# Five x buffers, the forget product in the determinant's buffer, and B times x in three real products

## The chip, the cores and the metric

The kernel runs on one core of a Trainium2 chip. The metric is the device time of one execution in microseconds (us). The core's engines are TensorE (PE; its weight loads are PEld), VectorE (DVE), ScalarE (ACT), GpSimd (POOL) and SyncE (SP). Each runs its own list of instructions in order, and semaphores hold an instruction until others have done their part.

## The reference, cut to what matters

The input is x of shape (16, 128, 128, 128): batch, H, W and 128 channels, of which 64 are real and 64 imaginary parts (C = 128, H in the kernel's shapes = 64).

```python
# x_ri = layer-norm of x over channels
forget_gate = sigmoid(x_ri @ Wf + bf + 2.0)
input_gate  = sigmoid(x_ri @ Wi + bi)
delta = softplus(x_ri @ Wd + bd) * 0.1
A_f, B_f = fft2 of the padded 7x7 taps            # one complex number per (h, w, channel)
mag = sqrt(Ar**2 + Ai**2 + 1e-08)
scale = 0.95 * sigmoid(mag) / (mag + 1e-08)       # Ar, Ai are multiplied by scale
Bx_r = Br * x_r - Bi_ * x_i
Bx_i = Br * x_i + Bi_ * x_r
inp  = delta * input_gate * Bx                    # real and imaginary parts
for 16 steps:                                     # h starts at 0
    h_r, h_i = fg_r * (Ar*h_r - Ai*h_i) + inp_r, fg_i * (Ar*h_i + Ai*h_r) + inp_i
x = x + h
# then, over all tokens: layer-norm, W, batch-norm, y = sigmoid(wx_t + y @ V.T) along t, x + y
```

The sixteen steps are linear in h, so per element they are a 2x2 matrix applied sixteen times. The kernel sums the series in closed form from the matrix's trace and determinant, doubling the power level by level.

## The kernel before

Phase 1 walks over the 128 values of h. One "row" is 128 values of w on the partitions by 16 batches of 128 channels, so a full tile is 128x2048 and a tile of one complex half is 128x1024. A row passes through a software pipeline: in iteration r the engines work on row r (loading, mean and variance, normalising), r-1 (transposes, gates, magnitudes), r-2 (B times x, A times the input, trace, determinant, levels) and r-3 (the last levels, the products with x, the second layer-norm). Which row's step stands where in an engine's list is fixed in the text of the function `row(r, m)` that each engine has. Rows 0 to 11 are written out, rows 12 to 119 are a loop of twelve rows per pass (a "jump" is the way back to its start), the rest is written out again. Phase 2 is the recurrence over 16384 tokens; it begins when all rows are done.

The names that matter here:

- X holds rows of x, in four buffers (`x_row`). SP loads a row once the row four back was stored and its second layer-norm was taken (`lnx_ready`). The result is added into X by accumulating DMAs that POOL issues: first from PAS (`prod_a`), then from VVS (`inp_vec`).
- B times x (L743, L759 and the two products at L838, L842 on DVE): PAS = x times (Br, Br), PBuf (`prod_b`) = x with its halves crossed times (-Bi, Bi), each in two 128x1024 pieces per row. TensorE adds the two through an identity matrix into PSUM (`add_up`), and DVE multiplies the sum from PSUM with the gates.
- FPROD (`forget_prod`, L493) is the product of the two forget gates, made by POOL; times a coefficient it becomes the determinant DT1 (`det1`, L462). POOL also makes TR1 (`trace1`, L452) and HS2 - DT2 (L490).
- K1, HS1, HS2, HS4, NN and KK are steps of the levels on DVE. L766 is the level-1 step on HS2, L755 the K1 step ahead of it. The printed names of some tiles are those of a buffer that they share: `half` is HS1, HS2 or HS4, `det` a determinant or KK, `trace` a trace, `mag` the magnitude or its square.
- coef holds the spectral numbers of a row. DVE finishes them with coef3 (L752); ScalarE then reads the next row's sums out of PSUM into coef, msq and raw (L637 to L639); mag2 (L770) is the squared magnitude made from msq.
- moments() and `bn_stats` (L792 to L802, L859 to L866) take means and variances; the power -0.5 of the variances runs on POOL (L487, L499).
- `bank_free` makes TensorE wait until the reader of a PSUM bank is done.

Of the kernel before, what the change touches and what calls it, by code (L numbers as in the profile page):

```python
# [8 lines left out]
ALU = mybir.AluOpType  # L9
# [17 lines left out]
def metaformer(nc, x, gate_w, gate_b, taps, dft, ident_in, ffn_w, ffn_v, gamma, beta, out):  # L27
# [17 lines left out]
    with ExitStack() as whole:  # L45
# [13 lines left out]
        with ExitStack() as ctx:  # L59
# [17 lines left out]
            FSUM, FPROD, TR1, DT1, HS1, DT2, TR2, TR4, HS2, DT4, HS4, NN, K1 = [  # L77
                sb(n, [P, NB, H]) for n in ("forget_sum", "forget_prod", "trace1", "det1", "half1", "det2", "trace2",
                                            "trace4", "half2", "det4", "half4", "n_coef", "k1_coef")]
            KK = DT4  # L80
# [16 lines left out]
            bias_all = sb("bias_all", [P, 3 * C])  # L97
            w_last = sb("gate_w_last", [P, 3 * C])
# [53 lines left out]
            norm1_ready = sem("norm1_ready")  # L152
# [4 lines left out]
            scalar_coef = sem("scalar_coef")  # L157
# [6 lines left out]
            trace1_half_sq = sem("trace1_half_sq")  # L164
# [12 lines left out]
            xn3 = sem("xn3")  # L177
            xn_0 = sem("xn_0")
# [8 lines left out]
            LAST_DEPTH = 3  # L187
# [3 lines left out]
            def rows(eng, row):  # L191

                for r in range(1 * 12):
                    row(r, r % 12)
                with eng.Fori(1, ROWS // 12) as i:
                    for m in range(12):
                        row(12 * i + m, m)
                for r in range(ROWS // 12 * 12, ROWS + LAST_DEPTH):
                    row(r, r % 12)
# [19 lines left out]
            def _(sp):  # L219
# [8 lines left out]
                def row(r, m):  # L228
                    if on(r):
                        if from_row(r, 1):  # L230
                            sp.wait_ge(coef_sums, r)
                            sp.sem_inc(sync_step, 1)
                        if from_row(r, 4):
                            sp.wait_ge(lnx_ready, 2 * (r - 4) + 2)
                            sp.sem_inc(sync_step, 1)
                        if from_row(r, 4):
                            sp.wait_ge(x1_stored, 16 * (r - 3))
                            sp.sem_inc(sync_step, 1)
                        for b in (0, HB):
                            sp.dma_start(X[m % 4][:, b:b + HB, :],  # L240
                                         x_rows[bass.ds(r, 1), :, b:b + HB].rearrange("o w b c -> w (o b) c")).then_inc(x_loaded, 16)
                        sp.dma_start(E[:, :], dft[bass.ds(r, 1)].rearrange("o k w -> k (o w)")).then_inc(dft_loaded, 16)
                    if on(r - 3):
                        sp.wait_ge(x1_ready0, 16 * (r - 2))
                        sp.sem_inc(sync_step, 1)
                        sp.wait_ge(x1_ready1, 16 * (r - 2))
                        sp.sem_inc(sync_step, 1)
                        sp.dma_start(x1_rows[bass.ds((r - 3), 1)].rearrange("o w b c -> w (o b) c"), X[(m - 3) % 4][:, :, :]).then_inc(x1_stored, 16)
                        sp.wait_ge(norm2_ready, r - 2)
                        sp.sem_inc(sync_step, 1)  # L250
                        for i, src in enumerate((rstd2, nmr2)):
                            sp.dma_start(norm_rows[i, bass.ds((r - 3), 1)].rearrange("o w b -> w (o b)"), src[:, :]).then_inc(norm_stored, 16)
# [6 lines left out]
            def _(pe):  # L259
# [7 lines left out]
                TURN_READERS = [(coef_raw, 1, 0, 0), (xnt0, 1, 0, 0), (xnt_ready_1, 3, 0, 0), (xnt_ready_1, 3, 1, 0), (xnt_ready_1, 3, 2, 0)]  # L267
                GATE_READERS = [(gate_read_1, 9, 2, 1), (gate_read_1, 9, 4, 1), (gate_read_1, 9, 3, 1), (gate_read_1, 9, 6, 1), (gate_read_1, 9, 5, 1), (gate_read_1, 9, 7, 1), (gate_read_1, 9, 8, 1), (gate_read_2, 2, 1, 1), (gate_read0, 1, 0, 0), (gate_read_2, 2, 0, 1), (gate_read_1, 9, 0, 0), (gate_read_1, 9, 1, 0)]
                ADD_READERS = [(inp_ready, 4, 3, 2), (fah_ready_2, 2, 1, 2), (fah_ready_3, 2, 1, 2), (fah_ready_3, 2, 0, 2), (inp_ready, 4, 0, 1), (inp_ready, 4, 1, 1), (scalar_coef, 2, 0, 2), (scalar_coef, 2, 1, 2), (inp_ready, 4, 2, 1), (fah_ready_2, 2, 0, 1)]
# [37 lines left out]
                def row(r, m):  # L307
                    if on(r):
                        bank_free(TURN_READERS, 1, 0, r)
                        pe.wait_ge(dft_loaded, 16 * (r + 1))  # L310
                        nc.tensor.matmul(psT[:, :, :].rearrange("p a b -> p (a b)")[:, 0:5 * H], E[:, :], taps_sb[:, :], start=True, stop=True).then_inc(coef_sums, 1)
                    if on(r - 1):
                        bank_free(GATE_READERS, 4, 0, r)
                        for b in range(4):
                            last = nc.tensor.matmul(psG[:, 0, b * C:(b + 1) * C], XNT[:, 12 + b, :], wg[:, 2 * C:3 * C], start=True, stop=True)
                        last.then_inc(gate_sums_1, 1)
                        bank_free(GATE_READERS, 4, 1, r)
                        for b in range(4):
                            last = nc.tensor.matmul(psG[:, 1, b * C:(b + 1) * C], XNT[:, 8 + b, :], wg[:, 0 * C:1 * C], start=True, stop=True)
                        last  # L320
                        bank_free(GATE_READERS, 4, 2, r)
                        for b in range(4):
                            last = nc.tensor.matmul(psG[:, 2, b * C:(b + 1) * C], XNT[:, 4 + b, :], wg[:, 0 * C:1 * C], start=True, stop=True)
                        last.then_inc(gate_sums_1, 1)
                    if on(r - 2):
                        bank_free(ADD_READERS, 2, 0, r)
                        add_up(0, 2, PAS[(m - 2) % 2], PBuf).then_inc(bx_sums2, 1)
                    if on(r - 1):
                        bank_free(GATE_READERS, 4, 3, r)
                        for b in range(4):  # L330
                            last = nc.tensor.matmul(psG[:, 3, b * C:(b + 1) * C], XNT[:, 4 + b, :], wg[:, 2 * C:3 * C], start=True, stop=True)
                        last
                        bank_free(GATE_READERS, 4, 4, r)
                        for b in range(4):
                            last = nc.tensor.matmul(psG[:, 0, b * C:(b + 1) * C], XNT[:, 4 + b, :], wg[:, 1 * C:2 * C], start=True, stop=True)
                        last.then_inc(gate_sums_1, 1)
                        bank_free(GATE_READERS, 4, 5, r)
                        for b in range(4):
                            last = nc.tensor.matmul(psG[:, 1, b * C:(b + 1) * C], XNT[:, 8 + b, :], wg[:, 2 * C:3 * C], start=True, stop=True)
                        last.then_inc(gate_sums_1, 1)  # L340
                    if on(r - 2):
                        bank_free(ADD_READERS, 2, 1, r)
# [12 lines left out]
                    if on(r - 1):
                        bank_free(GATE_READERS, 4, 7, r)
                        for b in range(4):
                            last = nc.tensor.matmul(psG[:, 3, b * C:(b + 1) * C], XNT[:, 8 + b, :], wg[:, 1 * C:2 * C], start=True, stop=True)
                        last
                    if on(r - 3):  # L360
                        pe.wait_ge(lnx_ready, 2 * (r - 3) + 1)
# [1046 lines left out]
```

## Time and profile before

| what | value |
|---|---|
| median of 3 runs | 7217.87 us (7214.93 to 7221.66) |
| the profiled execution | 7215.73 us, span 7213.9 us |
| DVE busy | 6494.4 us, 90% |
| PE busy | 6157.3 us, 85% |
| ACT busy | 5854.8 us, 81% |
| POOL busy | 3388.2 us, 47% |

The profile is one execution. The busy shares are means over two phases with different limits: phase 1 runs to about 5740 us, phase 2 takes the rest. So the sections below read phase 1 by itself: the busy time in a stretch, then one instruction that occurs once per row, then the timeline of single engines.

### The profile page before, as it was taken

Reading aid. Unit: us, or ns where it says so; the run is one execution under the profiler, and the core shown is the slowest. Engines: PE = TensorE matmul, PEld = TensorE weight load, DVE = VectorE, ACT = ScalarE, POOL = GpSimd, SP = SyncE. Lnnn points to the kernel's source line nnn. Section 1 sums busy time; section 2 is a strip of 40 time slices with the busy share of each in tenths; the row PEclk is TensorE's granted clock in tenths of the full one; section 3 lists DMA queues with packets and bytes.
Section 4 is the critical chain, followed back from the end, with each engine's and each line's share of the span. In section 5 each row is a group of like instructions: output and inputs, shape, how many; then the busy total and the mean of one; then the engine's idle time right before and its main releaser. Section 6 shows DMA issues by size and latency. Waiting matters only on the chain. (4 is left out here: it accounts for less than half of the span.)

```text
span 7213.9 us, 114284 instructions
## 1 busy us (share of the span) xinstructions
PE 6157.3 (85%) x32270; PEld 4453.6 (62%) x32270; DVE 6494.4 (90%) x14183; ACT 5854.8 (81%) x11639; POOL 3388.2 (47%) x1925
## 2 busy tenths in 40 slices
PE   6888888888888888888888888888888689999997
PEld 4555555555555555555555555555555478888886
DVE  7999999999999999999999999999999856666664
ACT  7999989989989989989989889889999555555553
POOL 4666656656556555656656656655666300000000
PEclk9999999999999999999999999999999899999998
DMA  6778778777778777878778777778778568888886
GB/s 131 172 169 172 171 163 172 173 165 168 171 162 173 172 161 172 171 162 172 171 161 172 174 163 171 169 162 172 171 170 172 131 158 201 202 202 202 202 201 136
DMA packets 1067129, 1232.34 MB, mean 171 GB/s; under 512 B 86608, under 2 KB 902736, under 8 KB 1033808
## 3 DMA queue, kind: packets, MB, share of 16 engines
q0 software_dynamic: 165888, 671.16, 49.0%
q1 hardware_dynamic: 900688, 554.81, 29.0%
q8 instruction: 225, 3.69, 0.2%
q14 instruction: 328, 2.69, 0.1%
HBM read 284.13 MB, written 270.53 MB: 77 GB/s over the span
## 5 line engine op out<-in xcount | busy, mean ns | idle before, releaser
L283 PE MATMUL ps_add<-prod_a,ident 128*128 128x512 f32 x2048 | 1277.3, 710 | 874.2 <-DVE prod_b L879 620.9
L283 PE MATMUL ps_add<-prod_b,ident 128*128 128x512 f32 x2048 | 1183.5, 663 | 0.0
L283 PEld LDWEIGHTS ps_add<-prod_a,ident 128*128 128x128 f32 x2048 | 384.4, 220 | 1130.6 <-issue 809.0
L1226 ACT ACTIVATE y_t<-ps_z,vec 128x256 f32<-128x256 f32 x1056 | 500.4, 474 | 455.8 <-PE ps_z L1160 455.8
L283 PEld LDWEIGHTS ps_add<-prod_b,ident 128*128 128x128 f32 x2048 | 447.9, 219 | 607.6 <-issue 607.6
L1303 DVE TENSOR_TENSOR out_half<-x_block,ps_out 128x512 f32<-128x512 f32 x512 | 351.7, 688 | 484.7 <-PE ps_out L1128 477.0
L452 POOL TENSOR_TENSOR trace<-forget_sum,coef 128x1024 f32<-128x1024 f32 x128 | 415.2, 3244 | 457.4 <-DVE k_coef L755 457.4
L1132 PE MATMUL ps_z<-ln_t,ws_t 128*128 128x256 f32 x2112 | 628.0, 379 | 1.4 <-ACT ln_t L1205 1.4
L1160 PE MATMUL ps_z<-y_t,v_t 128*128 128x256 f32 x2104 | 627.5, 380 | 0.0
L1290 DVE TENSOR_SCALAR ln_block<-x_block,norm 128x128 f32<-128x128 f32 x2112 | 578.2, 344 | 13.9 <-DMA x_block<-x_dram 9.8
L487 POOL TENSOR_TENSOR rstd_x<-var,minus_half 128x16 f32<-128x16 f32 x128 | 508.8, 3975 | 76.4 <-DVE var L728 76.2
L619 ACT ACTIVATE ln_x<-x_row,nmr_x,rstd_x 128x128 f32<-128x128 f32 x1024 | 408.0, 481 | 153.4 <-DVE nmr_x L884 153.4
L499 POOL TENSOR_TENSOR rstd_x<-var,minus_half 128x16 f32<-128x16 f32 x128 | 482.5, 3769 | 81.9 <-DVE var L728 81.9
L456 POOL DMA_DIRECT2D x_row<-prod_a x128 | 111.8, 873 | 816.8 <-DVE prod_a L780 802.8
L1132 PEld LDWEIGHTS ps_z<-ln_t,ws_t 128*128 128x128 f32 x2112 | 401.1, 190 | 56.0 <-ACT ln_t L1205 1.9
L1205 ACT ACTIVATE ln_t<-ps_in 128x512 f32<-128x512 f32 x528 | 301.3, 596 | 147.1 <-PE ps_in L1119 139.1
L630 ACT ACTIVATE ln_x<-x_row,nmr_x,rstd_x 128x128 f32<-128x128 f32 x1024 | 406.5, 480 | 0.0
L490 POOL TENSOR_TENSOR half<-half,det 128x1024 f32<-128x1024 f32 x128 | 379.4, 2964 | 39.8 <-ACT half L578 39.8
L462 POOL TENSOR_TENSOR det<-forget_prod,coef 128x1024 f32<-128x1024 f32 x128 | 345.5, 2699 | 0.0
L1160 PEld LDWEIGHTS ps_z<-y_t,v_t 128*128 128x128 f32 x2104 | 335.4, 191 | 11.8
L1119 PE MATMUL ps_in<-ident,ln_block 128*128 128x128 f32 x2112 | 298.4, 275 | 8.8 <-DVE ln_block L1290 8.4
L493 POOL TENSOR_TENSOR forget_prod<-forget 128x1024 f32<-128x1024 f32 x128 | 301.5, 2356 | 7.3 <-ACT forget L587 7.2
(228 smaller groups left out, 18466.7 us busy)
## 6 DMA issues: line engine op xcount, KB each, us to landing
x_block<-x_dram SPq DMA_DIRECT2D x264, 512.0 KB, 5.9
x_row<-in_x_dram SPq DMA_DIRECT2D x256, 512.0 KB, 5.4
soft<-soft_relu POOLq DMA_DIRECT2D x128, 1024.0 KB, 7.1
x_row<-prod_a POOLq DMA_DIRECT2D x256, 512.0 KB, 5.8
x_row<-inp_vec POOLq DMA_DIRECT2D x256, 512.0 KB, 6.1
x_dram<-x_row SPq DMA_DIRECT2D x128, 1024.0 KB, 5.1
out_dram<-out_half SPq DMA_DIRECT2D x1024, 128.0 KB, 3.1
forget_sum<-forget POOLq DMA_DIRECT2D x128, 512.0 KB, 4.6
```

The source lines that it names most:

```text
L283: last = nc.tensor.matmul(psA[bank][:, :, :], ident[:, :], four(t, g), start=t is terms[0], stop=t is terms[-1])
L452: TT(TR1[:, :, :], FSUM[:, :, :], coef[(m - 2) % 2][:, 0, :].unsqueeze(1).broadcast_to([P, NB, H]), ALU.mult).then_inc(trace1_ready, 1)
L487: TT(rstd1[:, :], moment[0][5][:, :], minus_half[:, :], ALU.pow).then_inc(root1_ready, 1)
L490: TT(HS2[:, :, :], HS2[:, :, :], DT2[:, :, :], ALU.subtract).then_inc(e2_ready, 1)
L499: TT(rstd2[:, :], moment[1][5][:, :], minus_half[:, :], ALU.pow).then_inc(root2_ready, 1)
L619: last = nc.scalar.activation(LNX[:, b, 0:C], X[(m - 3) % 4][:, b, :], ACT.Identity, bias=nmr2[:, b:b + 1], scale=rstd2[:, b:b + 1])
L630: last = nc.scalar.activation(LNX[:, b, 0:C], X[(m - 3) % 4][:, b, :], ACT.Identity, bias=nmr2[:, b:b + 1], scale=rstd2[:, b:b + 1])
L1132: nc.tensor.matmul(psZ[g][t % 2][:, 0:HALF], ws_t[:, :], LNT[n_slot % 2][:, chunks(g), t, :], start=True, stop=False)
L1160: nc.tensor.matmul(psZ[g][t % 2][:, 0:HALF], v_t[:, :], rhs, start=False, stop=True).then_inc(z_ready[g], 1)
L1226: nc.scalar.activation(Y[slot % 2][:, chunks(g), t, :], psZ[g][t % 2][:, 0:HALF].rearrange("p (j b) -> p j b", b=NB), ACT.Sigmoid, bias=ve ...
L1290: last = V.tensor_scalar(LN[slot % 2][:, j, :], XT[slot % 4][:, j, :], NORM[slot % 2][:, j:j + 1], NORM[slot % 2][:, TILES + j:TILES + j + ...
L1303: TT(o, XT[slot % 4][:, 4 * g:4 * g + 4, :], psO[g % 2][:, :, :], ALU.add).then_inc(added, 1)
```

## The change

- X has five buffers. SP's load waits only for the store of the row five back, and the store and the gram product run four rows behind instead of three (LAST_DEPTH).
- FPROD is the same memory as DT1, so POOL's determinant product works in place. The forget product now waits until DVE has read DT1 for the last time (`level1`).
- B times x takes three real products. The taps are combined beforehand, so that TensorE's x_r + x_i (`add_split`) times one coefficient (`coef[4]`), made by DVE from PSUM as a half-width PBuf, is shared by both parts; PAS is the crossed x times `coef[5:7]`; TensorE adds PAS and the shared part spread over both halves (`add_shared`). The two 128x1024 products L743 and L759 are gone, two products of 128x512 from PSUM come, and TensorE has four more terms per row.
- `bias_all` and `gate_w_last` share memory with SP and RL.
- Every engine's row is written in another order, and the loop is ten rows long.

```diff
-            X = [sb(f"x_row{i}", [P, NB, C]) for i in range(4)]
+            X = [sb(f"x_row{i}", [P, NB, C]) for i in range(5)]
+            FPROD = DT1
-            LAST_DEPTH = 3
+            LAST_DEPTH = 4
-                for r in range(1 * 12):
-                    row(r, r % 12)
-                with eng.Fori(1, ROWS // 12) as i:
-                    for m in range(12):
-                        row(12 * i + m, m)
+                for r in range(1 * 10):
+                    row(r, r % 10)
+                with eng.Fori(1, ROWS // 10) as i:
+                    for m in range(10):
+                        row(10 * i + m, m)
...
-                        if from_row(r, 4):
-                            sp.wait_ge(lnx_ready, 2 * (r - 4) + 2)
...
+                        add_split(0, 0, XN).then_inc(x_sums0, 1)
...
+                        pe.wait_ge(b_cross0, r - 1)
+                        add_shared(1, 0, PAS[(m - 2) % 2], PBuf).then_inc(bx_sums, 1)
...
-                        TT(full(PBuf, 0), crossed(XN, 0), cf2(coef[(m - 2) % 2], 5, False), M).then_inc(b_cross, 1)
-                        TT(full(PAS[(m - 1) % 2], 0), full(XN, 0), cf2(coef[(m - 1) % 2], 4, True), M)
+                        TT(full(PAS[(m - 1) % 2], 0), crossed(XN, 0), cf2(coef[(m - 1) % 2], 5, False), M)
+                        TT(halves(PBuf, 0)[:, :, 0:H], psA[0][:, :, :].rearrange("p a b -> p (a b)").rearrange("p (b c) -> p b c", c=H),
+                           coef[(m - 1) % 2][:, 4, :].unsqueeze(1).broadcast_to([P, HB, H]), M).then_inc(b_cross0, 1)
...
+                            pool.wait_ge(level1, 4 * (r - 2) + 3)
+                        TT(FPROD[:, :, :], FGS[(m - 1) % 2][:, 0, :, :], FGS[(m - 1) % 2][:, 1, :, :], ALU.mult).then_inc(forget_prod_ready, 1)
```

```python
                def add_split(bank, h, buf):
                    for k in range(2):
                        last = nc.tensor.matmul(psA[bank][:, :, :].rearrange("p a b -> p (a b)"), ident[:, :],
                                                halves(buf, h)[:, :, k * H:(k + 1) * H], start=k == 0, stop=k == 1)
                    return last
```

POOL's list before, in the loop, from the trace product to the forget product of a row (`det<-forget_prod,coef` makes DT1):

```order
L452 TENSOR_TENSOR trace<-forget_sum,coef 128x1024 [waits level1]
L454 ISA
L456 DMA x_row<-prod_a 128x1024 [waits matrix_part]
L457 REGISTER_ALU
L459 DMA x_row<-prod_a 128x1024 [waits matrix_part]
L462 TENSOR_TENSOR det<-forget_prod,coef 128x1024 [waits forget_prod_ready]
L467 DMA trace<-det 128x1024 [waits det1_ready,trace1_sq]
L473 DMA x_row<-inp_vec 128x1024 [waits matrix_added0,scalar_part]
L478 DMA x_row<-inp_vec 128x1024 [waits matrix_added1,scalar_part]
L482 DMA half<-det 128x1024 [waits trace1_half_sq]
```

POOL's list now, from the forget product (`det<-forget`, into DT1's buffer) to the product on HS2:

```order
L499 TENSOR_TENSOR det<-forget 128x1024 [waits level1]
L500 ISA
L502 TENSOR_TENSOR det<-det,coef 128x1024 [waits forget_prod_ready,coef_step_1]
L452 ISA
L454 DMA x_row<-prod_a 128x1024 [waits matrix_part]
L455 REGISTER_ALU
L457 DMA x_row<-prod_a 128x1024 [waits matrix_part]
L459 REGISTER_ALU
L460 TENSOR_TENSOR trace<-forget_sum,coef 128x1024 [waits forget_summed]
L463 DMA trace<-det 128x1024 [waits trace1_sq]
```

The forget and determinant products now stand together behind level1, and the trace product stands behind the two x_row<-prod_a DMAs.

DVE's list before, in the loop, from coef3 (L752) past L766 to mag2 (L770):

```order
L752 SCALAR_TENSOR_TENSOR coef<-mag_sq 128x64 [waits coef_step_2]
L755 SCALAR_TENSOR_TENSOR k_coef<-trace,half 128x1024 [waits level2_3]
L759 TENSOR_TENSOR prod_b<-xn,coef 128x1024 [waits ah_sums]
L762 TENSOR_TENSOR prod_a<-ps_add,forget 128x512 [waits ah_sums]
L763 TENSOR_TENSOR prod_a<-ps_add,forget 128x512
L765 REGISTER_ALU [waits e1_added]
L766 SCALAR_TENSOR_TENSOR half<-half 128x1024 [waits level1]
L767 SCALAR_TENSOR_TENSOR k_coef<-k_coef,det 128x1024
L770 SCALAR_TENSOR_TENSOR mag<-mag_sq 128x64 [waits coef_raw]
```

DVE's list now, from coef3 (L840) over NN (L843), a product from PSUM and nmr (L848) to mag2 (L850) and the sixteen bn_stats:

```order
L840 SCALAR_TENSOR_TENSOR coef<-mag_sq 128x64 [waits coef_step_1]
L842 ISA
L843 SCALAR_TENSOR_TENSOR n_coef<-trace,det 128x1024 [waits level2]
L845 TENSOR_TENSOR prod_a<-ps_add,forget 128x512 [waits ah_sums_2]
L848 SCALAR_TENSOR_TENSOR nmr_x<-mean_sum,rstd_x 128x16 [waits root1_ready]
L850 SCALAR_TENSOR_TENSOR mag<-mag_sq 128x64 [waits coef_raw]
L854 BN_STATS stats_x<-x_row 128x6 [waits x1_ready0]
L854 BN_STATS stats_x<-x_row 128x6 x3
L856 BN_STATS stats_x<-x_row 128x6 x4
L859 BN_STATS stats_x<-x_row 128x6 [waits x1_ready1]
```

mag2 moved from between two level-1 steps to the place right ahead of the bn_stats of the second layer-norm.

ACT's list before, in the loop, around the normalising of L626, which waits for DVE's L743 (b_cross):

```order
L619 ACTIVATE ln_x<-x_row,nmr_x,rstd_x 128x128 x7
L624 REGISTER_ALU [waits b_cross]
L626 ACTIVATE xn<-x_row,nmr_x,rstd_x 128x128 [waits norm1_ready]
L626 ACTIVATE xn<-x_row,nmr_x,rstd_x 128x128 x3
L630 ACTIVATE ln_x<-x_row,nmr_x,rstd_x 128x128 x8
```

ACT's list now, in the loop, around the reading of coef, which waits for coef3 (coef_step_1), and the square into HS2 (L600), for which POOL's L478 waits:

```order
L589 ACTIVATE forget<-ps_gate 128x4x2x64
L593 REGISTER_ALU
L594 REGISTER_ALU [waits coef_step_1]
L596 ACTIVATE coef<-ps_turn 128x192 [waits coef_sums]
L597 ACTIVATE mag_sq<-ps_turn 128x128
L598 ACTIVATE coef_raw_sb<-ps_turn 128x128
L600 ACTIVATE half<-trace 128x1024
```

The square into HS2 now follows directly on the reading of coef; before, gate sums stood ahead of it.

## Rows read from the trace of the kernel before

**Rows 1.** Busy time by engine in a stretch: us, each engine's busy (instructions), clock, DMA.

```profile
2000.00:3000.00 1000.00, 834.69 (x4181) 565.16 (x4180) 981.06 (x2034) 892.03 (x1748) 600.33 (x340) 0.93 0.78 168
```

**Rows 2.** Line L766 in two stretches: count, duration ns min/median/max, first and last start.

```profile
L766 DVE SCALAR_TENSOR_TENSOR half<-half x11: 2176/2184/2193, 2126.9 to 2563.2; 128x1024 f32<-128x1024 f32 x11
...
L766 DVE SCALAR_TENSOR_TENSOR half<-half x13: 2176/2184/2193, 2030.9 to 2563.2; 128x1024 f32<-128x1024 f32 x13
```

**Rows 3.** Timeline of DVE: start us, length us, instruction [idle before <-releaser].

```profile
2024.75 1.21 DVE L743 TENSOR_TENSOR prod_b<-xn,coef 128x1024 f32<-128x1024 f32 x1
...
2027.32 0.22 DVE L752 SCALAR_TENSOR_TENSOR coef<-mag_sq 128x64 f32<-128x64 f32 x1
2027.46 1.22 DVE L755 SCALAR_TENSOR_TENSOR k_coef<-trace,half 128x1024 f32<-128x1024 f32 x1
2028.60 1.22 DVE L759 TENSOR_TENSOR prod_b<-xn,coef 128x1024 f32<-128x1024 f32 x1
2029.73 0.68 DVE L762 TENSOR_TENSOR prod_a<-ps_add,forget 128x512 f32<-128x512 f32 x1
2030.33 0.68 DVE L763 TENSOR_TENSOR prod_a<-ps_add,forget 128x512 f32<-128x512 f32 x1
2030.93 2.18 DVE L766 SCALAR_TENSOR_TENSOR half<-half 128x1024 f32<-128x1024 f32 x1
```

**Rows 4.** Timeline of POOL in the same row.

```profile
2024.28 0.86 POOL L507 DMA_DIRECT2D det<-n_coef  x1 [1.69 <-DVE det L739]
2028.76 3.27 POOL L452 TENSOR_TENSOR trace<-forget_sum,coef 128x1024 f32<-128x1024 f32 x1 [3.63 <-DVE k_coef L755]
...
2039.50 0.87 POOL L459 DMA_DIRECT2D x_row<-prod_a  x1 [0.27 <-issue]
2040.06 2.70 POOL L462 TENSOR_TENSOR det<-forget_prod,coef 128x1024 f32<-128x1024 f32 x1
```

**Rows 5.** Timeline of PE: pairs of adding terms, with and without idle time ahead.

```profile
2013.28 1.13 PE L283 MATMUL ps_add<-prod_a,ident 128*128 128x512 f32 x2 [0.50 <-DVE prod_a L855]
2014.24 1.02 PE L283 MATMUL ps_add<-prod_b,ident 128*128 128x512 f32 x2
...
2021.20 2.05 PE L283 MATMUL ps_add<-prod_a,ident 128*128 128x512 f32 x2 [5.04 <-DVE prod_b L879]
```

**Rows 6.** Timeline of DVE: two groups of four bn_stats.

```profile
2013.14 0.86 DVE L859 BATCH_NORM_STATS2 stats_x<-x_row 128x6 f32<-128x128 f32 x4
2013.92 0.85 DVE L861 BATCH_NORM_STATS2 stats_x<-x_row 128x6 f32<-128x128 f32 x4
```

**Rows 7.** Timeline of DVE in the last rows of phase 1.

```profile
5642.58 3.38 DVE L852 SCALAR_TENSOR_TENSOR n_coef<-trace,det 128x1024 f32<-128x1024 f32 x1
```

**Rows 8.** Timeline of POOL at the same place.

```profile
5640.10 2.47 POOL L490 TENSOR_TENSOR half<-half,det 128x1024 f32<-128x1024 f32 x1 [2.91 <-ACT half L578]
5642.53 2.35 POOL L493 TENSOR_TENSOR forget_prod<-forget 128x1024 f32<-128x1024 f32 x1
```

**Rows 9.** Timeline of ACT: two starts behind DVE, the reading of coef, and L578.

```profile
2010.78 1.06 ACT L591 ACTIVATE half<-trace 128x1024 f32<-128x1024 f32 x1 [0.18 <-DVE trace L845]
...
2026.08 1.65 ACT L626 ACTIVATE xn<-x_row,nmr_x,rstd_x 128x128 f32<-128x128 f32 x4 [0.58 <-DVE prod_b L743]
...
2030.71 0.31 ACT L637 ACTIVATE coef<-ps_turn 128x192 f32<-128x192 f32 x1
...
2031.24 1.65 ACT L643 ACTIVATE xn<-x_row,nmr_x,rstd_x 128x128 f32<-128x128 f32 x4
...
5638.94 1.08 ACT L578 ACTIVATE half<-trace 128x1024 f32<-128x1024 f32 x1
```

**Rows 10.** Timeline of DVE: L845, and two starts around the nmr step.

```profile
2009.54 1.21 DVE L845 SCALAR_TENSOR_TENSOR trace<-det,trace 128x1024 f32<-128x1024 f32 x1
...
2022.39 0.16 DVE L736 SCALAR_TENSOR_TENSOR nmr_x<-mean_sum,rstd_x 128x16 f32<-128x16 f32 x1
2022.48 1.21 DVE L739 SCALAR_TENSOR_TENSOR det<-det 128x1024 f32<-128x1024 f32 x1
```

More of the change, by code:

```diff
@@ L76, in metaformer @@
             LNX = sb("ln_x1", [P, NB, C + 2])
-            FSUM, FPROD, TR1, DT1, HS1, DT2, TR2, TR4, HS2, DT4, HS4, NN, K1 = [
-                sb(n, [P, NB, H]) for n in ("forget_sum", "forget_prod", "trace1", "det1", "half1", "det2", "trace2",
+            FSUM, TR1, DT1, HS1, DT2, TR2, TR4, HS2, DT4, HS4, NN, K1 = [
+                sb(n, [P, NB, H]) for n in ("forget_sum", "trace1", "det1", "half1", "det2", "trace2",
                                             "trace4", "half2", "det4", "half4", "n_coef", "k1_coef")]
+            FPROD = DT1
             KK = DT4
@@ L427, in row @@
                         last.then_inc(xn_turned, 1)
[L428 to L432 removed]
+                        bank_free(GATE_READERS, 4, 8, r)
+                        pe.wait_ge(xnt_ready_1, 3 * (r - 1) + 2)
+                        for b in range(4):
+                            last = nc.tensor.matmul(psG[:, 0, b * C:(b + 1) * C], XNT[:, 8 + b, :], wg[:, 2 * C:3 * C], start=True, stop=True)
@@ new lines, in row @@
+                    if on(r - 2):
+                        bank_free(ADD_READERS, 2, 10, r)
+                        pe.wait_ge(a_straight, r - 1)
+                        add_up(0, 0, PAS[(m - 2) % 2], PBuf).then_inc(ah_sums_2, 1)
+                    if on(r - 1):
+                        bank_free(GATE_READERS, 4, 10, r)
+                        for b in range(4):
+                            last = nc.tensor.matmul(psG[:, 2, b * C:(b + 1) * C], XNT[:, 12 + b, :], wg[:, 2 * C:3 * C], start=True, stop=True)
+                        last.then_inc(gate_sums_1, 1)
@@ L433, in row @@
+                    if on(r - 4):
+                        pe.wait_ge(lnx_ready, 2 * (r - 4) + 2)
+                        for b in range(1 * HB, 2 * HB):
+                            last = nc.tensor.matmul(psM[:, 0:C + 1], LNX[:, b, 0:C], LNX[:, b, 0:C + 1], start=False,
+                                                    stop=fixed((r - 4)) and (r - 4) == ROWS - 1 and b == NB - 1 and 1 == 1)
+                        last.then_inc(gram_added, 1)
+                    if on(r - 1):
                         bank_free(GATE_READERS, 4, 11, r)
-                        pe.wait_ge(xnt_ready_1, 3 * r + 3)
@@ L616, in row @@
-                    if on(r - 3):
-                        act.wait_ge(norm2_ready, r - 2)
-                        for b in range(0 * HB, 1 * HB):
-                            last = nc.scalar.activation(LNX[:, b, 0:C], X[(m - 3) % 4][:, b, :], ACT.Identity, bias=nmr2[:, b:b + 1], scale=rstd2[:, b:b + 1])
-                        last.then_inc(lnx_ready, 1)
+                        act.wait_ge(gate_sums_1, 6 * (r - 1) + 5)
+                        sums = psG[:, 1, :].rearrange("p (b c) -> p b c", c=C)
@@ L730, in row @@
                 def row(r, m):
-                    if on(r - 2):
-                        v.wait_ge(coef_step_1, 6 * (r - 2) + 6)
-                        TT(coef[(m - 2) % 2][:, 0:3:2, :], raw[:, :].rearrange("p (k c) -> p k c", k=2), scale[:, :].unsqueeze(1).broadcast_to([P, 2, H]), M).then_inc(coef_step_2, 1)
+                    if on(r - 3):
+                        v.wait_ge(level2, 6 * (r - 3) + 6)
+                        STT(K1[:, :, :], TR1[:, :, :], 1.0, HS2[:, :, :], A, M).then_inc(level1, 1)
@@ L782, in row @@
                     if on(r - 2):
-                        v.wait_ge(bx_sums_1, 3 * (r - 2) + 1)
-                        v.wait_ge(gain, 2 * (r - 2) + 1)
-                        TT(four(VVS[(m - 2) % 2], 0), psA[0][:, :, :], four(IG, 0), M).then_inc(inp_ready, 1)
-                    if on(r - 1):
-                        v.wait_ge(mag_guess_ready, r)
-                        STT(mag_newton[:, :], mag2[:, :], -0.5, guess_sq[:, :], M, M).then_inc(coef_step_1, 1)
-                    if on(r):
-                        v.wait_ge(x_loaded, 32 * (r + 1))
-                        for b in range(0, 4):
-                            last = V.bn_stats(stats1[:, b, :], X[m % 4][:, b, :])
@@ L793, in row @@
-                    if on(r - 2):
-                        v.wait_ge(bx_sums_1, 3 * (r - 2) + 2)
-                        TT(four(VVS[(m - 2) % 2], 1), psA[1][:, :, :], four(IG, 1), M).then_inc(inp_ready, 1)
-                    if on(r):
-                        for b in range(4, 8):
-                            last = V.bn_stats(stats1[:, b, :], X[m % 4][:, b, :])
+                        v.wait_ge(gate_read_2, 2 * (r - 2) + 1)
+                        v.wait_ge(soft_added, 16 * (r - 1))
+                        STT(full(IG, 0), full(SP, 0), 0.1, full(IG, 0), M, M).then_inc(gain, 1)
@@ L856, in row @@
+                    if on(r):
+                        v.wait_ge(root1_ready, r + 1)
+                        STT(nmr1[:, :], moment[0][2][:, :], -0.5, rstd1[:, :], M, M)
+                        v.wait_ge(coef_raw, r + 1)
+                        STT(mag2[:, :], msq[:, 0:H], SPECTRAL_EPS, msq[:, H:2 * H], A, A).then_inc(mag2_ready, 1)
                     if on(r - 3):
                         v.wait_ge(x1_ready0, 16 * (r - 2))
+                        for b in range(4, 8):
+                            last = V.bn_stats(stats2[:, b, :], X[(m - 3) % 5][:, b, :])
```

666 lines of the change are left out of this document (329 added, 337 removed).

## The prediction, made before the changed kernel ran

> **What bounds the kernel now.** The table of busy time in a stretch comes first. In the thousand microseconds from 2000, all inside phase 1, VectorE (DVE) is busy for 981.06, ScalarE 892.03, TensorE 834.69, GpSimd (POOL) 600.33 [rows 1]. DVE is full, the others are not. Next, the starts of L766, which DVE runs once per row. Eleven starts from 2126.9 to 2563.2 are ten periods of **43.63 us**; thirteen from 2030.9 to 2563.2 hold one jump of the row loop and last 532.3, so a jump costs 532.3 - 12 x 43.63 = 8.7 [rows 2]. Two jumps, 17.4, are nearly all of the 18.9 that DVE lacks in rows 1: in a plain row nothing but its own queue holds DVE. Phase 2 is not touched, so the forecast is 128 rows times a change in the DVE row, plus what happens at jumps and at the ends.
>
> Third, the DVE timeline beside POOL's. L755 and L759, 128x1024 with both inputs in SBUF, are 1.22 long and 1.14 apart from start to start; L762 and L763, 128x512 with one input from PSUM, .68 and .60 apart [rows 3]. L766, of the first kind, takes 2.18. POOL's L452 starts at 2028.76, .16 after L759, and runs 3.27, to 2032.03 [rows 4]; L759 keeps its 1.22, POOL evidently waits for it, L762 and L763 pass beside POOL unhurt, and L766, issued at 2030.93, is held until some .13 before POOL ends. So a POOL product and a DVE instruction with two SBUF inputs exclude each other, and the one that began first keeps the way to its end. L766 pays .96 per row for that.
>
> **The change part by part.** *Three real products.* L743 and L759 go: 2 x 1.14. Two PSUM-source products of 128x512 come, at the .60 of L762 [rows 3]: together -1.08 per row. The new ones read a broadcast coefficient; were they as dear as a 128x1024 one, they would cost .54 more each, and nothing nearby suggests less than .60.
>
> *L766's wait.* "trace1" (L452) moves behind the two x_row<-prod_a DMAs, away from this place: -.96.
>
> *POOL's three other products.* In the new order FPROD, into DT1's buffer, waits for the last read of DT1 (the third level1 step, starting at S). Its end is S+1.21, POOL follows .08 later (L755 ends 2028.68, L452 starts 2028.76 [rows 3, 4]), and a free product lasts 2.35 (L493 [rows 8]): POOL holds from S+1.3 to about S+3.52. On DVE stand 1.14, a 64-wide .14 (L752 to L755), two PSUM products and four bn_stats, .78 [rows 6], so mag_inv_mag (64 wide, two SBUF inputs) asks at S+3.26 and waits .26. DT1's own product follows and, at the 2.70 of L462 [rows 4], holds to about S+6.3; HS2-KK asks at S+5.8: a wait of .15 to .5. I take .3. TR1 starts .56 after its second DMA issue (L459 to L462), and such an issue follows its DVE product by .6 (L739 ends 2023.69, L507 starts 2024.28 [rows 4, 10]): with R the first "matrix" product, R+2.35+.59+.56 = R+3.5, to R+6.0 or so. The second in_gate product comes at R+5.38 (2.27, 1.14, .78 and 1.20): .2 to .65, I take .55. All this adds **1.1** per row.
>
> *HS2's POOL product against mag2.* Here the sum is decided. In the new order mag2 (64 wide, two SBUF inputs) is the last such instruction ahead of sixteen bn_stats, 3.1 us of DVE work that POOL cannot disturb. Both it and POOL's HS2-DT2 hang on coef3 (start T). On DVE: coef3 .14, NN 1.14, a PSUM product .60 [rows 3], nmr .09 (L736 to L739 [rows 10]): mag2 at **T+1.97**. On the other side: coef3 ends at T+.22; ScalarE reads the wait; coef, msq and raw take .53 (L637 to L643), HS2's square 1.08 (L578 [rows 9]), and POOL starts .08 after that (L578 ends 5640.02, L490 starts 5640.10 [rows 8]). What is left is the step from DVE to ScalarE, and rows give two prices. With a single wait on the instruction it is .03 (L845 ends 2010.75, L591 starts 2010.78 [rows 9, 10]). For L626 it is .12 (L743 ends 2025.96, L626 starts 2026.08 [rows 3, 9]), and there the order shows that the late wait, b_cross, sits on a register instruction ahead of it. L596 has the same build inside the loop: coef_step_1, the late one, stands on the register instruction (L594). So POOL starts at T+.22+.12+.53+1.08+.08 = **T+2.03** in loop rows, .06 behind mag2. By the .03 it would be T+1.94, ahead of it. The rows outside the loop have both waits in another form, with coef_step_1 on L596 itself; there I expect POOL first.
>
> The Trainium skill (Perfetto Trace Analysis, "Sequencer-only Instruction" and "DVE / Act Engine Instruction") says that an instruction of the sequencer waits in the sequencer, which decodes the next only afterwards, while an engine's instruction waits in a queue beside the engine. By that the loop rows pay the longer step; the two rows just compared agree, .12 against .03.
>
> If mag2 is first, POOL's 2.35 lies beside bn_stats and costs nothing; if POOL is first, mag2 waits for nearly all of it, 2.2. The nearest row is L852: DVE started it at 5642.58, .05 after L493 (5642.53), and it took 3.38 instead of 1.22 [rows 7, 8]. So .05 behind is lost; L759 at .16 ahead won. A lead of .06 lies between them; I take it as won.
>
> *TensorE.* Two sums x_r+x_i per row, two terms each of .96 or .86 (2013.28, 2014.24, next pair [rows 5]): +3.6 on a TensorE that has 36.4 of 43.6 busy. It fits, but DVE now waits at x_sums1, ah_sums_3 and inp_vec when TensorE runs late, and TensorE runs at half its clock after its longest idle, 5.04, where a pair takes about twice the .96 (2.05 against 1.13 to its modelled end [rows 5]). From below 0, since nothing before waits there in a plain row; from above about 1.2, one doubled pair. I take .35, as TensorE's idle shrinks with the added terms.
>
> *Depth and DMA.* A fifth x buffer, loads no longer waiting for lnx_ready, and accumulating DMAs with more time to land: 0, since DVE is not waiting for DMA in a plain row [rows 1, 2]; what hides them is a whole row of DVE work. If a landing came late, bn_stats or TR1 would wait for it.
>
> *Loop of ten rows.* Before, rows 12 to 119 give eight jumps; now rows 10 to 119 give ten: +17. A gram stage one row later adds nothing to DVE's last row.
>
> **Sum.** 43.63 - 1.08 - .96 + 1.1 + .35 = 43.04, -.59 per row, -76 in 128 rows; +17 for jumps; outside the loop 10 first and 8 last rows, of which I let two thirds lose 2.2: +26. From the profiled execution's 7215.7 that is 7183; the median of the runs is 2 higher, so **7185**. With both ends of the waits (-.6, +.6 per row) this case reaches from 7105 to 7260.
>
> **Rivals.** *POOL gets there first in the loop too.* Same code, with .06 of lead lost, for instance by a shorter square (L591's lasts 1.06 [rows 9]) or a lock that POOL asks for early. Price 2.2 x 110 loop rows = 242, less some 15 that TensorE then no longer delays: 7185 + 227 = 7412, slower. It decides at a lead of about zero. The Trainium skill states this lock (SBUF — State Buffer, "SBUF: two separate sides": whoever starts first gets the pair for the whole instruction and the other fully blocks); rows 3 and 7 agree, at .96 and 2.17 lost.
>
> *DT1 catches mag_inv_mag.* If ah_sums_3 comes .5 late, mag_inv_mag asks after FPROD has given way and DT1 holds: 2.5 instead of .26, the .3 at HS2-KK vanish; +1.9 x 128 = 243, 7428. For it: TensorE's half clock; against: between the product that makes ah_sums_3's last input and the one that reads it DVE has over 5 us of its own work.
>
> *Nothing meets.* No wait on POOL or TensorE: 41.59 per row, -261 + 17: 6973. Against it stands the arithmetic of S and R above.
>
> *The PSUM products are dear.* As 128x1024 ones, +1.08 x 128 = 138: 7323.
>
> **How the numbers follow.** Forecast .64, POOL first .20, DT1 .08, nothing meets .05, dear products .03. The range 7090 to 7430 leaves out "nothing meets" and about half of the two slow ones. A measurement here can tell about 0.2%, 14 us. Of the forecast's .64 about .45 lie below 7203, .12 within 7203 to 7232, .07 above; with the rivals: faster .50, same .12, slower .38.
>
> **What would show it.** In the new trace mag2 (L850) lasts .21 in loop rows and about 2.4 in rows outside the loop; POOL's L478 starts some .06 after it. L739, the old L766's step, lasts 1.21. mag_inv_mag (L755) lasts near .5, HS2-KK (L769) and the second in_gate product (L792) 1.4 to 1.8. The plain row period is near 43.0. The forecast fails if mag2 lasts 2.4 in loop rows, if L755 does, or if DVE shows idle time behind TensorE of over a microsecond per row.

## The result, and the profile after

| kernel | median us | range | against before |
|---|---|---|---|
| before | 7217.87 | 7214.93 to 7221.66 | |
| changed | 7111.34 | 7109.10 to 7114.79 | ratio 0.9853 (0.983 to 0.9875) |

The change makes the kernel 106.5 us faster; the forecast was 33 us faster, with a range from 7090 to 7430. The profiled executions differ by 104.6 (spans 7213.9 and 7109.3). Starts in the two timelines say where:

| from, to | before | after | difference |
|---|---|---|---|
| start, last group of row 3's first bn_stats (L802, L783) | 105.9 | 97.1 | -8.8 |
| the same of row 3, the same of row 127 | 5480.4 | 5409.3 | -71.1 |
| there, the copy of the gram sums | 152.0 | 148.5 | -3.5 |
| that copy, the last pair of y_t on ScalarE (phase 2) | 1416.9 | 1416.7 | -0.2 |
| last pair of y_t, end | 58.7 | 37.7 | -21.0 |

The busy table of the changed kernel answers to [rows 1]:

```profile
2000.00:3000.00 1000.00, 897.38 (x4456) 595.62 (x4457) 978.10 (x2076) 901.41 (x1795) 576.27 (x348) 0.98 0.81 172
```

DVE is as full as before; TensorE gained 63, and its granted clock is 0.98 instead of 0.93. The row period, from coef3's starts in a stretch without a jump (line view, as [rows 2]), is (2553.3 - 2164.9) / 9 = 43.16 against 43.63:

```profile
L840 DVE SCALAR_TENSOR_TENSOR coef<-mag_sq x10: 210/212/214, 2164.9 to 2553.3; 128x64 f32<-128x64 f32 x10
```

Its rows are not alike: single periods are 42.7 or 43.5. The place that the prediction named as decisive, in a loop row, on DVE, ScalarE and POOL:

```profile
2119.80 0.21 DVE L840 SCALAR_TENSOR_TENSOR coef<-mag_sq 128x64 f32<-128x64 f32 x1
2121.75 0.21 DVE L850 SCALAR_TENSOR_TENSOR mag<-mag_sq 128x64 f32<-128x64 f32 x1
```

```profile
2120.12 0.33 ACT L596 ACTIVATE coef<-ps_turn 128x192 f32<-128x192 f32 x1 [0.71 <-DVE coef L840]
```

```profile
2121.81 2.38 POOL L478 TENSOR_TENSOR half<-half,det 128x1024 f32<-128x1024 f32 x1 [1.74 <-ACT half L600]
```

mag2 (L850) starts .06 ahead of POOL and lasts .21, as forecast, and does so in all 110 loop rows (the line's view, as above):

```profile
L850 DVE SCALAR_TENSOR_TENSOR mag<-mag_sq x110: 209/213/217, 416.4 to 5181.3; 128x64 f32<-128x64 f32 x110
```

The DVE groups of the same stretch as the busy table (mean ns of one | idle before, releaser), with the four waits that the prediction priced:

```profile
L792 DVE SCALAR_TENSOR_TENSOR in_gate<-soft,in_gate 128x1024 f32<-128x1024 f32 x23 | 36.1, 1571 | 0.0
L769 DVE SCALAR_TENSOR_TENSOR half<-half,det 128x1024 f32<-128x1024 f32 x23 | 29.8, 1297 | 0.0
...
L739 DVE SCALAR_TENSOR_TENSOR half<-half 128x1024 f32<-128x1024 f32 x23 | 28.2, 1225 | 0.0
...
L790 DVE TENSOR_TENSOR inp_vec<-ps_add,in_gate 128x512 f32<-128x512 f32 x23 | 15.8, 687 | 12.7 <-PE ps_add L294 12.7
...
L761 DVE TENSOR_TENSOR prod_b<-ps_add,coef 128x512 f32<-128x512 f32 x23 | 15.6, 680 | 2.3 <-PE ps_add L286 2.3
...
L755 DVE SCALAR_TENSOR_TENSOR mag_inv_mag<-mag,inv_mag 128x64 f32<-128x64 f32 x23 | 12.5, 544 | 0.0
```

L739, the step that was L766, is at 1.23 instead of 2.18. mag_inv_mag loses .33 (.29 in a plain row; in the rows at jumps it meets POOL's next product and loses up to 1.7), HS2-KK (L769) .08, in_gate (L792) .36, and DVE idles .65 per row behind TensorE (15.0 in 23 rows). Most of that idle time is not TensorE's own. The waits of TensorE and DVE from 600 to 5200 (us in total, times, longest):

```profile
PE ps_add L300 <- DMA det<-n_coef: 39.5, 43, 1.5
```

```profile
DVE inp_vec L790 <- PE ps_add L294: 61.2, 73, 1.5
DVE k_coef L732 <- issue: 38.3, 8, 5.7
DVE prod_a L746 <- issue: 13.8, 9, 2.0
DVE prod_b L761 <- PE ps_add L286: 10.5, 49, 1.1
```

TensorE's sum of K1 and KK (L300) waits for a DMA landing, and what is queued behind it on TensorE, the sums for inp_vec, comes late to DVE; e1 tries this. The two waits with "issue" are the jumps of the loop.

### The profile page after: what moved, and what is told of

It is laid out like the page before. It is cut to its first block and busy times, and to the rows that moved or that the text cites. A ratio compares the mean times of both kernels' runs of the same rounds, so it can differ in the third digit from the quotient of the medians.

```text
span 7109.3 us, 116781 instructions
## 1 busy us (share of the span) xinstructions
PE 6409.4 (90%) x33294; PEld 4564.9 (64%) x33294; DVE 6336.0 (89%) x14185; ACT 5796.9 (82%) x11641; POOL 3193.4 (45%) x1925
## 5 line engine op out<-in xcount | busy, mean ns | idle before, releaser
L280 PE MATMUL ps_add<-prod_a,ident 128*128 128x512 f32 x1024 | 600.5, 671 | 310.1 <-DVE prod_b L878 306.6
L475 POOL TENSOR_TENSOR rstd_x<-var,minus_half 128x16 f32<-128x16 f32 x128 | 489.8, 3827 | 301.3 <-DVE var L727 301.3
L484 POOL TENSOR_TENSOR rstd_x<-var,minus_half 128x16 f32<-128x16 f32 x128 | 482.4, 3769 | 263.3 <-DVE var L727 263.3
L1297 DVE TENSOR_SCALAR ln_block<-x_block,norm 128x128 f32<-128x128 f32 x2112 | 578.0, 341 | 13.6 <-DMA x_block<-x_dram 9.3
L286 PE MATMUL ps_add<-xn,ident 128*128 128x512 f32 x1024 | 506.4, 618 | 88.7 <-DVE prod_a L746 56.8
L280 PE MATMUL ps_add<-prod_b,ident 128*128 128x512 f32 x1024 | 580.4, 651 | 0.0
L499 POOL TENSOR_TENSOR det<-forget 128x1024 f32<-128x1024 f32 x128 | 302.1, 2361 | 531.3 <-DVE k_coef L740 531.3
L293 PE MATMUL ps_add<-prod_a,ident 128*128 128x512 f32 x1024 | 524.8, 594 | 0.0
L294 PE MATMUL ps_add<-prod_b,ident 128*128 128x512 f32 x1024 | 523.8, 593 | 0.0
L280 PEld LDWEIGHTS ps_add<-prod_a,ident 128*128 128x128 f32 x1024 | 179.9, 210 | 438.8 <-issue 373.4
L478 POOL TENSOR_TENSOR half<-half,det 128x1024 f32<-128x1024 f32 x128 | 307.1, 2400 | 225.6 <-ACT half L600 225.6
L280 PEld LDWEIGHTS ps_add<-prod_b,ident 128*128 128x128 f32 x1024 | 214.8, 210 | 283.1 <-issue 283.1
L286 PEld LDWEIGHTS ps_add<-xn,ident 128*128 128x128 f32 x1024 | 187.7, 194 | 292.9 <-issue 189.2
L294 PEld LDWEIGHTS ps_add<-prod_b,ident 128*128 128x128 f32 x1024 | 194.8, 190 | 245.3 <-issue 245.3
```

The source lines that it names most:

```text
L280: last = nc.tensor.matmul(psA[bank][:, :, :], ident[:, :], four(t, g), start=t is terms[0], stop=t is terms[-1])
L286: last = nc.tensor.matmul(psA[bank][:, :, :].rearrange("p a b -> p (a b)"), ident[:, :], halves(buf, h)[:, :, k * H:(k + 1) * H], start=k ...
L293: nc.tensor.matmul(out, ident[:, :], four(own, g), start=True, stop=False)
L294: return nc.tensor.matmul(out.rearrange("p b (k c) -> p b k c", k=2), ident[:, :], four(shared, g)[:, :, 0:H].unsqueeze(2).broadcast_to([P ...
L475: TT(rstd1[:, :], moment[0][5][:, :], minus_half[:, :], ALU.pow).then_inc(root1_ready, 1)
L484: TT(rstd2[:, :], moment[1][5][:, :], minus_half[:, :], ALU.pow).then_inc(root2_ready, 1)
```

## The experiments

All are edits of the changed kernel, but for the last.

| run | median us | against before (95%) |
|---|---|---|
| e1_dma_first | 7033.49 | 0.9744 (0.9727 to 0.976) |
| e2_loop20 | 7064.76 | 0.9793 (0.9776 to 0.9809) |
| e3_mag2_late | 7139.04 | 0.9895 (0.9879 to 0.9912) |
| e4_four_products | 7321.38 | 1.015 (1.0133 to 1.0167) |
| e6_dma_loop20 | 7008.50 | 0.971 (0.9694 to 0.9726) |
| e7_mag2_lost | 7417.02 | 1.0277 (1.026 to 1.0294) |
| e8_wait_swapped | 7109.86 | 0.9851 (0.9835 to 0.9868) |
| b1_before_loop24 | 7152.08 | 0.9912 (0.9894 to 0.993) |

**e1, the DMA that TensorE waits for.** In the changed kernel POOL issues soft (1 MB), det<-n_coef and forget_sum one after the other.

```diff
-                        nc.gpsimd.dma_start(SP[:, :, :], RL[:, :, :], accum_op=ALU.add).then_inc(soft_added, 16)
                         nc.gpsimd.dma_start(KK[:, :, :], NN[:, :, :], accum_op=ALU.add).then_inc(n2_added, 16)
+                        nc.gpsimd.dma_start(SP[:, :, :], RL[:, :, :], accum_op=ALU.add).then_inc(soft_added, 16)
```

> Changed kernel, but POOL issues the DMA det<-n_coef (n2_added) ahead of the DMA soft<-soft_relu instead of behind it. Theory A (late landing): in some 45% of rows TensorE's add of KK waits for that landing and DVE then waits 1.2 us at L790, 0.8 net per row; without the 1 MB transfer ahead it lands in 7 to 8 us instead of 9.4 to 10.8, the slow rows vanish, and the kernel takes 50 us less, about 7060. Theory B (TensorE itself is late by its added terms and by its clock): 7111 as before, within 15.

Measured: 7033.49. In the table of DMA issues (KB each, us to landing) det<-n_coef took 7.5 in the kernel before, and in the changed kernel and then in e1:

```profile
det<-n_coef POOLq DMA_DIRECT2D x128, 512.0 KB, 9.4
```

```profile
det<-n_coef POOLq DMA_DIRECT2D x128, 512.0 KB, 4.7
```

In e1 the wait of L300 for this DMA is gone from the list, and DVE's are down to this (600 to 5100):

```profile
DVE inp_vec L790 <- PE ps_add L294: 15.1, 52, 0.3
DVE prod_b L761 <- PE ps_add L286: 12.7, 43, 1.7
DVE k_coef L732 <- issue: 7.0, 5, 3.2
DVE prod_a L746 <- issue: 6.6, 5, 2.2
```

Nearly every plain row is at 42.7 now. Theory A holds for the landing and the slow rows, but not for the size of its gain, 50. Of the 78 gained over the changed kernel some 40 come from plain rows (the waits at L790 fall from 61.2 to 15.1) and nearly as much from the jumps (L732 and L746 fall from 52.1 to 13.6). Why the jumps became cheaper was not tried.

**e2, a loop of twenty rows.**

```diff
-                with eng.Fori(1, ROWS // 10) as i:
-                    for m in range(10):
-                        row(10 * i + m, m)
+                with eng.Fori(1, ROWS // 20) as i:
+                    for m in range(20):
+                        row(20 * i + m, m)
```

> Changed kernel with a loop of 20 rows instead of 10: 20 rows written out ahead, 4 jumps instead of 10. Theory A (a price per jump, 6.4 us of excess each in the changed kernel's trace): 6 jumps less, 38 us less, about 7073. Theory B (the price is that of fetching instructions, whichever row they are for): no gain, 7111 within 15, and more excess at each jump.

Measured: 7064.76, 47 less than the changed kernel (43 by the two ratios), 7 to 8 per jump that is gone. Theory A.

**e3, mag2 behind POOL by a step of 64 columns.**

```diff
+                        V.tensor_scalar(mag_newton[:, :], taps_sb[:, 0:H], 1.0, None, M)
                         STT(mag2[:, :], msq[:, 0:H], SPECTRAL_EPS, msq[:, H:2 * H], A, A).then_inc(mag2_ready, 1)
```

> Changed kernel with one more 64-wide single-input step on DVE (0.14 us) right ahead of mag2, whose result nothing reads. It turns mag2's lead of 58 ns over POOL's product L478 into a lag of some 75 ns in loop rows. Theory A (the first to begin keeps the way): mag2 lasts 2.3 us instead of 0.21 in every row, 2.1 + 0.14 per row, about +270 us, 7380. Theory B (a step of 64 columns slips in, since mag2 was not held at a lag of 21 ns in the rows outside the loop): +0.14 per row, +18 us, 7129.

Measured: 7139.04, near B's 7129, but mag2 is held in part of the rows, so B is not the reason. The extra step takes .10, so in loop rows the lag is 45 ns, and mag2 still goes first:

```profile
2138.94 0.21 DVE L851 SCALAR_TENSOR_TENSOR mag<-mag_sq 128x64 f32<-128x64 f32 x1
```

```profile
2138.89 2.49 POOL L478 TENSOR_TENSOR half<-half,det 128x1024 f32<-128x1024 f32 x1 [1.74 <-ACT half L600]
```

Outside the loop, where the lag is 120, mag2 lasts 2.39 and POOL's product 2.42:

```profile
207.19 2.39 DVE L851 SCALAR_TENSOR_TENSOR mag<-mag_sq 128x64 f32<-128x64 f32 x1
```

```profile
207.07 2.42 POOL L478 TENSOR_TENSOR half<-half,det 128x1024 f32<-128x1024 f32 x1 [1.67 <-ACT half L600]
```

So A's rule is right with an offset: POOL's claim counts somewhat after its recorded start. Sixteen held rows at 2.17 and 128 extra steps at .10 would be 48 above the changed kernel; it is 28. DVE's waits at the jumps are 21.2 instead of 52.1; the rest of the difference was not followed.

**e8, ScalarE's two waits exchanged.**

```diff
+                        act.wait_ge(coef_sums, r + 1)
                         if from_row(r, 1):
                             act.wait_ge(coef_step_1, 8 * (r - 1) + 8)
-                        act.wait_ge(coef_sums, r + 1)
```

> Changed kernel with ScalarE's two waits ahead of reading coef in the other order: in the loop the register instruction then carries coef_sums, which is early, and the reading of coef itself carries coef_step_1, the late one. Theory A (a late wait on a register instruction costs .08 us more than one on the engine's instruction): POOL's product L478 starts 0.08 earlier against mag2 in loop rows, from 58 ns behind it to some 21 ns ahead, as in the rows outside the loop; mag2 still lasts 0.21, since it did there, and the time stays at 7111 within 15. Theory B (the lag of the loop rows has another cause): the lead of mag2 stays at 58 ns.

Measured: 7109.86. In loop rows ScalarE now reads coef .03 after coef3's end, not .11, and mag2 starts 22 ns behind POOL instead of 58 ahead; outside the loop it turned the other way, 38 ahead. mag2 lasts .21 in all. Theory A in each point: POOL is first in the loop now, and the time stays.

```profile
2119.97 0.21 DVE L840 SCALAR_TENSOR_TENSOR coef<-mag_sq 128x64 f32<-128x64 f32 x1
2121.92 0.21 DVE L850 SCALAR_TENSOR_TENSOR mag<-mag_sq 128x64 f32<-128x64 f32 x1
```

```profile
2120.21 0.33 ACT L596 ACTIVATE coef<-ps_turn 128x192 f32<-128x192 f32 x1 [0.62 <-DVE coef L840]
```

```profile
2121.90 2.46 POOL L478 TENSOR_TENSOR half<-half,det 128x1024 f32<-128x1024 f32 x1 [1.66 <-ACT half L600]
```

**e7, both edits together.** The diffs of e3 and e8.

> The same swap, and one more 64-wide single-input step on DVE ahead of mag2 (0.10 us, its result is not read): mag2 starts some 125 ns behind POOL's L478 in every row. Theory A (beyond a lag of between 45 and 123 ns POOL keeps the way): mag2 lasts 2.39 in all rows as it did outside the loop with the extra step alone; 2.17 + 0.10 per row, less what TensorE then delays no longer (0.4): 7111 + 128 x 1.9 = 7350. Theory B (the long mag2 outside the loop came from being outside the loop): 7111 + 13 = 7124.

Measured: 7417.02. mag2 lasts 2.38 in loop rows (lag 125) and outside them (lag 65):

```profile
L851 DVE SCALAR_TENSOR_TENSOR mag<-mag_sq x100: 2375/2384/2397, 529.2 to 5090.4; 128x64 f32<-128x64 f32 x100
```

Theory A; the price over the changed kernel was 306 rather than 240, more than 128 x (2.17 + 0.10) = 291. What was to come back behind TensorE did not: from 600 to 5200 DVE waits 93 behind it instead of 72. The jumps give back, with waits of 1.3 instead of 52.1. These figures do not add up to 306, and the rest is open. Less the extra step's 13, e7 stands 186 above before: that hung on some tens of nanoseconds.

**e4, the three products undone.**

```diff
-                        TT(halves(PBuf, 1)[:, :, 0:H], psA[1][:, :, :].rearrange("p a b -> p (a b)").rearrange("p (b c) -> p b c", c=H),
-                           coef[(m - 2) % 2][:, 4, :].unsqueeze(1).broadcast_to([P, HB, H]), M).then_inc(b_cross1, 1)
+                        TT(full(PBuf, 1), full(XN, 1), cf2(coef[(m - 2) % 2], 4, True), M).then_inc(b_cross1, 1)
```

and likewise the first half; add_split and the combining of taps left out.

> Changed kernel with B times x as in the kernel before: PBuf is x times one coefficient as two 128x1024 products on DVE, the x_r + x_i sums on TensorE are left out, the taps are not combined. Order, buffers and loop stay. By the sum of the prediction: DVE +1.08 us per row, TensorE -3.4 us, so DVE's waits for TensorE (0.4 per row with L790 and L761) vanish: +0.7 per row, about 7200. Rival (the TensorE terms cost as much as the DVE products save): 7111 within 15.

Measured: 7321.38, 210 above the changed kernel, not 90. A plain row is 45.1. The product on the second half now has two SBUF inputs, and it meets POOL's determinant product; the other half (L883) does not:

```profile
L756 DVE TENSOR_TENSOR prod_b<-xn,coef 128x1024 f32<-128x1024 f32 x22 | 58.3, 2651 | 0.0
...
L883 DVE TENSOR_TENSOR prod_b<-xn,coef 128x1024 f32<-128x1024 f32 x22 | 26.8, 1218 | 0.0
```

```profile
2128.24 2.80 DVE L756 TENSOR_TENSOR prod_b<-xn,coef 128x1024 f32<-128x1024 f32 x1
```

```profile
2127.61 2.35 POOL L500 TENSOR_TENSOR det<-det,coef 128x1024 f32<-128x1024 f32 x1
```

1.08 for the longer products plus 2.65 - 1.22 = 1.43 for this meeting is 2.5 against plain rows of 42.7; in_gate is held some .3 longer, and the waits behind TensorE that vanish give some back. By these rows, the form of the new products (one input from PSUM) is worth more in this order than their smaller size; e4 changes both at once.

**e6, the best of these.** e1 and e2 together.

> Changed kernel with both edits: det<-n_coef issued ahead of soft<-soft_relu, and a loop of 20 rows. With the early DMA the ten jumps show only some 2.5 us of excess each in the trace (0.4 to 8.6), so six jumps less are worth 6 x 2.5 = 15: 7033 - 15 = 7018. If the two gains added in full: 7111 - 78 - 46 = 6987.

Measured: 7008.50, between the two numbers: 2.9% below before and the fastest kernel of this study.

**b1, the kernel before with a loop of 24 rows.** The edit is e2's, from 12 to 24.

> Kernel before with a loop of 24 rows instead of 12: 24 rows written out ahead, 3 jumps instead of 8. If a jump costs the 8.7 us that its trace shows, whatever the code ahead, 5 x 8.7 = 44 us less: 7218 - 44 = 7174. If the price is that of fetching instructions for the first time, the longer code gives it back: 7218 within 15.

Measured: 7152.08, 64 less. The busy table (PE, PEld, DVE, ACT, POOL) from just after the last y_t to the end, before, changed, b1:

```profile
7156.10:7213.90 57.80, 5.92 (x33) 4.18 (x33) 7.39 (x13) 0.01 (x1) 0.00 (x0) 0.56 0.30 58
```

```profile
7072.50:7109.30 36.80, 5.92 (x33) 4.18 (x33) 7.40 (x13) 0.01 (x1) 0.00 (x0) 0.60 0.47 90
```

```profile
7107.00:7145.60 38.60, 5.91 (x33) 4.17 (x33) 7.40 (x13) 0.27 (x1) 0.00 (x0) 0.62 0.46 85
```

The same work takes 57.8, 36.8 and 38.6. So 64 is 44 for five jumps, at the price of [rows 2], and 20 at the end of the program. The second part has nothing to do with x buffers or products: another length of the loop alone brings it, and the shorter loop of the changed kernel has it as well as the longer one of b1.

The traces show where the 20 us are. After the last piece of work on any engine, SP goes through empty passes of loops that only test a flag (L984, in the changed kernel L991). The first three take 7.8, 8.3 and 8.0 in the kernel before, against 3.6, 1.3 and 1.3 in the changed kernel and in b1, which is 18 of the 20. While SP is in these passes and the one after them, the DMA queue for instructions brings 17 packets of 8 KB in the kernel before and 2 in each of the others. So it looks as if SP waits for its own instructions, pass after pass; no run tried that by itself.

## Why the prediction was right in direction and a third of the size

- **The lead of mag2** came as derived: .06 in loop rows, because a late wait on a register instruction costs .08 more. e8 moved that wait and the lead went with it, .11 against .03 from DVE's end to ScalarE's start. The Trainium skill (Perfetto Trace Analysis, "Sequencer-only Instruction") has an instruction of the sequencer wait in the sequencer itself; .11 against .03 agrees with it.
- **"It decides at a lead of about zero" failed.** In e8 POOL is ahead by 22 ns in the loop, mag2 is free, and the time is that of the changed kernel. So the .06 was not what kept mag2 free, and the rival "POOL gets there first", as it was stated, would not have cost its 227.
- **e7 near the rival's time is luck.** The rival's 7412 stood on 7159 for the kernel with no held row and a price of 253 for holding it; measured are 7111 and 306, the extra step's 13 among it.
- **The plain row** was forecast at 43.04 and is 43.16 in the stretch above. The parts are less good: removed products and L766 as priced; mag_inv_mag .33 (forecast .26), HS2-KK .08 (.3), in_gate .36 (.55), TensorE .65 (.35). Their errors cancel: 1.42 against 1.46.
- **"Outside the loop ... two thirds lose 2.2: +26" failed.** There POOL started 21 ns ahead, as derived, and mag2 was not held:

```profile
244.75 2.46 POOL L478 TENSOR_TENSOR half<-half,det 128x1024 f32<-128x1024 f32 x1 [1.66 <-ACT half L600]
```

```profile
244.77 0.21 DVE L850 SCALAR_TENSOR_TENSOR mag<-mag_sq 128x64 f32<-128x64 f32 x1
```

Measured: 0. The step took zero lead as the point of decision. The runs put it at a POOL lead between some 45 ns (e3, mag2 free) and 65 ns (e7, held). The row that the step leaned on, L852 held at 53 ns [rows 7, 8], is no clean case: POOL's product ahead of that one, L490, ran until 5642.57, .01 before L852's start. The Trainium skill (SBUF — State Buffer, "SBUF: two separate sides") gives the lock to whoever starts first; by the recorded starts these runs differ from that by some 50 ns, and the measurement decides.
- **"Loop of ten rows ... +17" failed.** Ten jumps do not cost 8.7 each here. In the lists of waits from 600 to 5200, DVE loses 38.3 + 13.8 = 52.1 at ten jumps, against 45.5 + 18.9 = 64.4 at eight before:

```profile
DVE inp_vec L854 <- PE ps_add L283: 45.5, 8, 6.0
DVE coef L733 <- issue: 18.9, 8, 2.5
```

That is 12 less; by the row periods around the jumps (71 above plain rows in all, against 73) it is 2 less. So all jumps together cost some 6 less, give or take 5, not 17 more. The price of a jump was taken over from an order in which DVE waited six microseconds for TensorE after it.
- **The ends were counted as nothing** and gave -33: -21 after the last y_t, of which b1 shows that it comes with another length of the loop, in SP's list, and -12 in filling and draining, whose cause is open.
- **"Depth and DMA: 0" failed inside the TensorE term.** Not TensorE's clock but det<-n_coef, landing in 9.4 instead of 7.5 because it goes out right behind 1 MB, made L790 wait. "DVE is not waiting for DMA in a plain row" was a statement on the old issue order; in the new one a landing reaches DVE through TensorE's queue. e1 shows its worth: 78 us in all, some 40 of them in plain rows.

Added up: +26, +17 and 0 should have been 0, -6 and -33, which makes 82; the row, some .1 longer than forecast, takes about 10 back, and the forecast fell short by 72 (33 against 104.6, by the profiled executions). That the row as a whole came out within .1 is in part luck, as its four waits did not come at the sizes that were forecast.

## What to carry to other kernels

Where two engines exclude each other, what a reordering is worth is settled by who starts first. The starts can be worked out to tens of nanoseconds from rows of the old trace, with the form in which each wait is compiled; how far ahead one must be has to be measured too, here some 50 ns by the recorded starts. Price a DMA by what is issued just ahead of it in the new order, and follow its landing through every in-order queue to the engine that is full. Two products that must share the time of another engine can be worth changing for where their inputs lie, not for their length.

## What was not expected

- The point of decision lies some 50 ns after POOL's recorded start; short of it POOL's product is longer by .08 to .11 (2.46 and 2.49 against 2.38), so it does wait.
- POOL's determinant product with its broadcast operand takes 2.37 in place, right behind the forget product, where the trace product with the same kind of operand takes 2.70 as L462 did in [rows 4]. That is part of why HS2-KK hardly waits; in about half of the rows it also asks .3 later than forecast.

```profile
L460 POOL TENSOR_TENSOR trace<-forget_sum,coef 128x1024 f32<-128x1024 f32 x23 | 62.0, 2696 | 0.0
...
L502 POOL TENSOR_TENSOR det<-det,coef 128x1024 f32<-128x1024 f32 x23 | 54.4, 2367 | 3.4
```

- The .33 between them is not the operand's. L460 starts by its record while the DMA issue ahead of it still runs, for another .30, and L462 in [rows 4] did too (.31):

```profile
2149.05 0.86 POOL L457 DMA_DIRECT2D x_row<-prod_a  x1 [0.26 <-issue]
2149.61 2.70 POOL L460 TENSOR_TENSOR trace<-forget_sum,coef 128x1024 f32<-128x1024 f32 x1
```

  In the one row in which no DMA issue stands right ahead of it, L460 takes 2.36 (at 55.68). So the 2.70 that the prediction gave to the determinant product held a piece of a DMA issue.
- The end of the program varies by 20 us with the length of a loop that ended 1400 us earlier, in passes in which SP has nothing to do.
